# A rebuilt opening and an earlier first product with the values, in a two-layer attention kernel on one core

### What is the reference?

```python
def layer0(x, wq, bq, wk, bk, wv, bv, wp, bp):          # x: (4, 32, 32, 128)
    q, k, v = x @ wq + bq, x @ wk + bk, x @ wv + bv
    attn = softmax((q @ k^T) * 128 ** -0.5)             # 1024 x 1024 for each image
    return (attn @ v) @ wp + bp + x

def layer1(x, gamma, beta, w_qkv, b_qkv, scale, w_out, b_out):
    h = group_norm(x, gamma, beta, groups=32, eps=1e-3)
    q, v, k = split(h @ w_qkv + b_qkv, 3)
    attn = softmax(scale * (q @ k^T))
    return (attn @ v) @ w_out + b_out + x
```

### What was edited?

- Loads: `wk` goes first on the sync queue, ahead of both halves of the first image; `bq` lands in a spare column of the folded weights.
- Opening: the order becomes the weights' transposes, `M`, a one-column product `f` (the bias of `q`), the transpose of the first x tile alone, the other three tiles of its half, the queries of the first tile, the second half of the image, `u`. Zero products stand at three places: six ahead of the weights' transposes, two ahead of `M`, two ahead of the first x tile. `u` becomes one product instead of three.
- The queries of tiles 1 to 3 move from ahead of the scores of step 0 to behind them; the row products and their sums are made for tile 0 alone first.
- The split of the first image's values moves on GpSimd from steps 3 and 4 into the opening.
- The product of the first four tiles with the values stands in steps 4 to 7 instead of 6 to 9, in two halves of 256 columns: tiles 0 and 1 in steps 4 and 5, tiles 2 and 3 in steps 6 and 7. Its finish stays at step 10.
- The output transpose of the last group but one goes to the free bank `scores1` instead of `aux`.

The diff, cut to its core (helpers, semaphores and the same new column slice in the other engines' readers are left out):

```diff
...
     CHUNKS = N // COLS
-    WARM_UP = 7
+    WARM_UP = {("wT", 0, 0): 6, ("M", 0, 0): 2, ("xT", 0, 0): 2}
     PER = COLS // P
...
     groups = [(m, PER) for m in range(0, SLOTS - PER, PER)] + [(SLOTS - PER, PER // 2), (SLOTS - PER // 2, PER // 2)]
+    EARLY = 2 + LAG
     pv_at, finish_at = {}, []
...
         for i in range(len(cuts) - 1):
-            pv_at[start + i] = (g, range(cuts[i], cuts[i + 1]))
+            if g:
+                pv_at[start + i] = (g, range(cuts[i], cuts[i + 1]), 0, tiles)
+            else:
+                half, keys = i // 2, i % 2
+                pv_at[EARLY + i] = (g, range(PER * keys, PER * (keys + 1)), 2 * half, 2)
         finish_at.append(start + len(cuts) - 1)
...
 
-    for i, use in enumerate([("wT", 0, 0), ("xT", 0, 0), ("M", 0, 0), ("xT", 0, 1), ("u", 0, 0), ("q", 0, 0),
-                              ("q", 0, 2)]):
+    for i, use in enumerate([("wT", 0, 0), ("M", 0, 0), ("f", 0, 0), ("xT", 0, 0), ("xT", 0, 2), ("q", 0, 0),
+                              ("xT", 0, 1), ("u", 0, 0)]):
         put(-1, i, *use)
+    put(0, 0, "q", 0, 2)
     put(TILES + 4, 0, "wT", 1, 0)
...
         fold_at = at + 4 + last_input
-        put(at, 0, "q", s, 1)
+        put(at, int(first), "q", s, 1)
         if s < B:
-            values_at[at + 3 * first], values_at[at + 3 + first] = (s, 0), (s, 1)
+            if s:
+                values_at[at], values_at[at + 3] = (s, 0), (s, 1)
         else:
...
     bank_of = dict.fromkeys(aux_number, "aux")
-    bank_of |= {("xT", 0, 0): "pT0", ("xT", 0, 1): "pT1", ("M", 0, 0): "y", ("u", 0, 0): "scores1", ("q", 0, 1): "pT0",
-                ("q", 0, 2): "y"}
+    bank_of |= {("o", len(groups) - 2, 0): "scores1", ("xT", 0, 0): "scores0", ("xT", 0, 2): "pT0", ("xT", 0, 1): "pT1", ("M", 0, 0): "y", ("f", 0, 0): "scores1",
+                ("u", 0, 0): "scores1", ("q", 0, 1): "y"}
     in_bank = {name: [aux_at[k] for k in aux_order if bank_of[aux_at[k]] == name] for name in bank_of.values()}
...
                     if b >= 2:
-                        sp.wait_ge(*freed(("xT", b - 2, c)))
+                        sp.wait_ge(*freed(("xT", b - 2, 2 if b == 2 and c == 0 else c)))
                         sp.wait_ge(v_lo_ready, (b - 2) * CHUNKS + c + 1)
-                        sp.wait_ge(dots_ready, (b - 2) * CHUNKS + c + 1)
+                        sp.wait_ge(dots_ready, (b - 2) * CHUNKS + c + 2)
                     sp.dma_start(x_in[b % 2][:, rows, :], x_tok[b, :, rows, :]).then_inc(x_ready[b][c], 16)
-                    if b == 0 and c == 0:
-                        sp.dma_start(w_in[0][:, 1, :], wk).then_inc(k_in, 16)
-
+
+            sp.dma_start(w_in[0][:, 1, :], wk).then_inc(k_in, 16)
             load_image(0)
...
 
-            def row_products(s, c):
+            def row_products(s, c, a=0, b=PER):
 
                 if s:
-                    pool.wait_ge(c_ready, (s - 1) * CHUNKS + c + 1)
+                    pool.wait_ge(c_ready, (s - 1) * CHUNKS + c + 2)
                 pool.wait_ge(x_ready[s][c], 16)
-                nc.gpsimd.tensor_tensor(dots[c][:, :, :P], x_in[s % 2][:, PER * c:PER * (c + 1), :],
-                                        u0[:, None, :P].broadcast_to([P, PER, P]), ALU.mult).then_inc(dots_ready, 1)
+                nc.gpsimd.tensor_tensor(dots[c][:, a:b, :P], x_in[s % 2][:, PER * c + a:PER * c + b, :],
+                                        u0[:, None, :P].broadcast_to([P, b - a, P]), ALU.mult).then_inc(dots_ready, 1)
 
             pool.wait_ge(ident_ready, 1)
-            pool.wait_ge(qk_bias_in, 16 * 2)
+            pool.wait_ge(qk_bias_in, 16)
             nc.gpsimd.tensor_scalar(bk_rows[:], ident[:], 0.0, b_in[0][:, WK[0]:WK[0] + 1], ALU.mult, ALU.add
                                     ).then_inc(bk_rows_ready, 1)
             pool.wait_ge(*freed(("u", 0, 0)))
             for c in range(CHUNKS):
                 nc.gpsimd.tensor_copy(dots[c][:, :, P], u0[:, P:P + 1].broadcast_to([P, PER])).then_inc(const_ready, 1)
-                row_products(0, c)
+                if c == 0:
+                    row_products(0, 0, 0, 1)
+                row_products(0, c, c == 0)
+
+            def split_values(s, c):
+
+                rows = slice(PER * c, PER * (c + 1))
+                if s >= 2:
+                    pool.wait_ge(y_ready, CHUNKS * (s - 1))
+                pool.wait_ge(x_ready[s][c], 16)
+                nc.gpsimd.tensor_copy(v_hi[s % 2][:, rows, :], x_in[s % 2][:, rows, :]).then_inc(v_hi_ready, 1)
+                pool.wait_ge(v_hi_ready, s * CHUNKS + c + 1)
+                nc.gpsimd.tensor_tensor(v_lo[s % 2][:, rows, :], x_in[s % 2][:, rows, :],
+                                        v_hi[s % 2][:, rows, :].bitcast(F32), ALU.subtract).then_inc(v_lo_ready, 1)
+
+            for c in range(CHUNKS):
+                split_values(0, c)
             nc.gpsimd.memset(ones[:], 1.0).then_inc(ones_ready, 1)
...
             act.dma_start(w_in[0][:, 0, :], wq).then_inc(q_in, 16)
-            for i, b in enumerate((bq, bk)):
-                act.dma_start(b_in[0][:, i:i + 1], column(b)).then_inc(qk_bias_in, 16)
+            act.dma_start(wqkT[0][:, 0, P:P + 1], column(bq)).then_inc(q_bias_in, 16)
+            act.dma_start(b_in[0][:, 1:2], column(bk)).then_inc(qk_bias_in, 16)
             nc.scalar.preload_act_table(ACT.Exp)
...
                     else:
-                        act.wait_ge(fb_ready, 1)
+                        act.wait_ge(*freed(("f", 0, 0)))
                     bias = fb[:, j:j + 1] if l else fb0[:]
...
+                    dve.wait_ge(aux_ready, u + 1)
+                    nc.vector.tensor_scalar(fb0[:], row[:, 0:1], -factor, None, ALU.mult).then_inc(freed(use)[0], 1)
                 elif kind == "M":
...
 
-            def sum_products(s, c):
-
-                k = s * CHUNKS + c
+            def sum_products(s, c, a=0, b=PER):
+
+                first = (s * CHUNKS + c) * PER
                 dve.wait_ge(const_ready, c + 1)
-                dve.wait_ge(dots_ready, k + 1)
-                nc.vector.tensor_reduce(c_all[:, k * PER:(k + 1) * PER], dots[c][:], AX.X, ALU.add
+                dve.wait_ge(dots_ready, s * CHUNKS + c + 1 + (b == PER))
+                nc.vector.tensor_reduce(c_all[:, first + a:first + b], dots[c][:, a:b, :], AX.X, ALU.add
                                         ).then_inc(c_ready, 1)
...
             first_uses = dict(uses(-1, 0))
-            for use in (("wT", 0, 0), ("M", 0, 0), ("xT", 0, 0), ("xT", 0, 1), ("q", 0, 0), ("q", 0, 2)):
+            for use in (("wT", 0, 0), ("M", 0, 0), ("f", 0, 0), ("xT", 0, 0), ("xT", 0, 2), ("q", 0, 0), ("xT", 0, 1)):
                 read_aux(use, first_uses[use])
-            sum_products(0, 0)
+            sum_products(0, 0, 0, 1)
             for n in range(END):
...
+                    sum_products(0, 0, 1)
+                if n == 2:
+                    read_aux(("q", 0, 1), aux_number["q", 0, 1])
+                if n == 3:
                     sum_products(0, 1)
                 if n - 1 in dots_at:
                     sum_products(*dots_at[n - 1])
                 for use, u in uses(n, 1):
-                    read_aux(use, u)
+                    if use != ("q", 0, 1):
+                        read_aux(use, u)
 
...
                 if kind == "xT":
-                    pe.wait_ge(x_ready[b][c], 16)
-                    for i in range(PER):
-                        last = nc.tensor.transpose(tiles[:, i, :], x_in[j][:, PER * c + i, :], ident[:])
+                    pe.wait_ge(x_ready[b][c % 2], 16)
+                    part = part_cols(s, c)
+                    for i, t in enumerate(range(part.start // P, part.stop // P)):
+                        last = nc.tensor.transpose(tiles[:, i, :], x_in[j][:, t, :], ident[:])
                 elif kind == "o":
+                    if bank_of[use] == "scores1":
+                        pe.wait_ge(max_ready, SLOTS)
                     pe.wait_ge(*summed(s))
...
                     last = nc.tensor.matmul(tiles[:, 0, :], wqkT[0][:, 0, :P], wqkT[0][:, 1, :P], start=True, stop=True)
+                elif kind == "f":
+                    pe.wait_ge(q_bias_in, 16)
+                    last = nc.tensor.matmul(row[:, 0:1], wqkT[0][:, 1, :P], wqkT[0][:, 0, P:P + 1], start=True, stop=True)
                 elif kind == "u":
                     pe.wait_ge(bk_rows_ready, 1)
-                    nc.tensor.matmul(tiles[:, 0, :], bk_rows[:], wqkT[0][:, 0, :P], start=True, stop=True)
-                    nc.tensor.matmul(tiles[:, 1, 0:1], bk_rows[:], b_in[0][:, WQ[0]:WQ[0] + 1], start=True, stop=True)
-                    last = nc.tensor.matmul(tiles[:, 1, 1:2], wqkT[0][:, 1, :P], b_in[0][:, WQ[0]:WQ[0] + 1],
-                                            start=True, stop=True)
+                    last = nc.tensor.matmul(row[:, :P + 1], bk_rows[:], wqkT[0][:, 0, :P + 1], start=True, stop=True)
                 elif kind == "fold":
...
                     i = 1 + j if l else 0
```

(66 more changed lines are left out.)

### What does the profiler show before the change?

How to read it: one execution, slowest core, us unless ns; L and a number is a source line. 1 busy time by engine, 2 the same in 40 slices (tenths; PEclk the granted TensorE clock), 3 DMA queues, 4 the chain that set the end, 5 groups by cost and what they waited for, 6 DMA issues and landing times.

```text
span 281.3 us, 4513 instructions
## 1 busy us (share of the span) xinstructions
PE 277.0 (98%) x1575; PEld 236.0 (84%) x1575; DVE 228.8 (81%) x422; ACT 178.2 (63%) x331; POOL 83.3 (30%) x131
## 2 busy tenths in 40 slices
PE   8999999999999999999999999999999999999995
PEld 8788888888888888887888888888888888888894
DVE  1899978798887998988887998869688687869962
ACT  3698666756856765675656847467566657566641
POOL 1878406705265055801102015410100101010000
PEclk9999999999999999999999999999999999999999
DMA  6211221110010100102010010111202121011212
GB/s 177 47 40 26 51 36 41 38 35 5 0 41 0 37 4 0 39 2 37 0 40 0 4 34 3 36 41 24 52 0 40 38 40 39 10 27 40 57 31 64
DMA packets 12613, 8.97 MB, mean 32 GB/s; under 512 B 2672, under 2 KB 11632, under 8 KB 12592
## 3 DMA queue, kind: packets, MB, share of 16 engines
q0 software_dynamic: 1680, 3.96, 6.7%
q1 hardware_dynamic: 10480, 4.66, 6.1%
q10 hardware_dynamic: 432, 0.07, 0.1%
HBM read 6.56 MB, written 2.13 MB: 31 GB/s over the span
## 4 chain that ended last, share of the span: by engine, by line
PE 98%; ACT 0%; issue 0%; DVE 0%
PE scores L982 32%; PE y L1025 31%; PE pT L1000 20%; PE aux L945 4%; PE aux L929 3%; PE aux L924 2%; PE aux L860 1%; PE scores L950 1%; PE scores L1025 1%; PE aux L854 1%; PE pT L854 0%; PE aux L917 0%; PE aux L889 0%; ACT o_tok L579 0%; PE pT L945 0%; PE y L945 0%
## 5 line engine op out<-in xcount | busy, mean ns | idle before, releaser
L806 DVE TENSOR_SCALAR_CACHE_REDUCE nscores<-scores,c_all 128x1024 f32<-128x1024 f32 x64 | 82.0, 1281 | 23.3 <-PE scores L982 22.9
L634 ACT ACTIVATE pT_hi<-pT 128x512 fp32r<-128x512 f32 x128 | 69.3, 595 | 25.3 <-PE pT L1000 24.4
L820 DVE TENSOR_TENSOR pT_lo<-pT,pT_hi 128x512 fp32r<-128x512 f32 x128 | 81.9, 682 | 2.8 <-ACT pT_hi L634 2.6
L640 ACT ACTIVATE probs<-nscores,neg_max 128x1024 f32<-128x1024 f32 x64 | 74.0, 1156 | 1.6 <-DVE nscores L806 1.4
L1000 PE MATMUL pT<-ident,probs 128*128 128x128 f32 x512 | 66.7, 273 | 0.0
L1000 PEld LDWEIGHTS pT<-ident,probs 128*128 128x128 f32 x512 | 59.0, 142 | 5.6 <-issue 0.6
L1025 PE MATMUL y<-pT_hi,v_hi 128*128 128x512 f32 (+1 forms) x128 | 54.5, 426 | 0.0
L982 PE MATMUL scores<-r_hi,q_hi 128*128 128x512 f32 x128 | 51.7, 404 | 0.0
L982 PE MATMUL scores<-r_lo,q_hi 128*128 128x512 f32 x128 | 50.7, 396 | 0.0
L982 PE MATMUL scores<-r_hi,q_lo 128*128 128x512 f32 x128 | 50.2, 394 | 0.0
L1025 PE MATMUL y<-pT_lo,v_hi 128*128 128x512 f32 (+1 forms) x128 | 49.5, 386 | 0.0
(11 more groups left out here) (161 smaller groups left out, 290.5 us busy)
## 6 DMA issues: line engine op xcount, KB each, us to landing
inv_all<-inv_rows POOLq DMA_DIRECT2D x15, 256.0 KB, 4.2
x_in<-in_x_dram SPq DMA_DIRECT2D x8, 256.0 KB, 3.2
out_dram<-o_tok SPq DMA_DIRECT2D x7, 256.0 KB, 2.4
out_dram<-o_tok SPq DMA_DIRECT2D x2, 128.0 KB, 1.8
inv_rows<-inv_sum POOLq DMA_DIRECT2D x15, 2.0 KB, 8.3
w_in<-in_L_conv_w_qkv_dram SPq DMA_DIRECT2D x1, 192.0 KB, 3.1
w_in<-in_L_conv_wq_dram ACTq DMA_DIRECT2D x1, 64.0 KB, 2.8
w_in<-in_L_conv_wk_dram SPq DMA_DIRECT2D x1, 64.0 KB, 3.0
```

What stands on the lines that cost most here:

```text
L634: nc.scalar.activation(pT_hi[g % 2][:, PER * half:PER * (half + 1), P * q:P * (q + 1)], pT[half][:], ACT.Copy).then_inc(pT_hi_ready[half], 1)
L640: nc.scalar.activation(probs[n % PBUFS][:], nscores[n % 2][:], ACT.Exp, scale=-1.0, bias=neg_max[:, n:n + 1], accum_out=row_sum[:, n:n + 1 ...
L806: nc.vector.tensor_scalar(nscores[n % 2][:], scores[n % 2][:], c_all[:, n:n + 1], None, ALU.subtract, ALU.min, accum_out=neg_max[:, n:n + ...
L820: nc.vector.tensor_tensor(pT_lo[g % 2][:, rows, cols], pT[half][:], pT_hi[g % 2][:, rows, cols].bitcast(F32), ALU.subtract).then_inc(pT_lo ...
```

### How long did it take before?

| | |
|---|---|
| median of 3 runs | 282.75 us (282.43 to 283.01) |
| profiled execution | 283.09 us, span of the trace 281.3 us |
| TensorE (PE) busy | 277.0 us, 98% |
| VectorE (DVE) busy | 228.8 us, 81% |
| ScalarE (ACT) busy | 178.2 us, 63% |
| GpSimd (POOL) busy | 83.3 us, 30% |
| granted TensorE clock, mean of the span | 1.00 |
| chain that ended last | PE 98% |

### Did it help?

Change in run time: +0.64%.

The changed kernel takes 284.31 us (median of 6, 284.09 to 285.04) against 282.65 us for the kernel before on the same chip (median of 6, 282.41 to 283.01): 1.0064 times as long, 95% interval 1.005 to 1.0077, so 1.66 us slower. The profiled execution took 284.37 us with a span of 282.6 us. TensorE is busy for 277.8 us, 0.8 more than before, and still 98% of the span.

What follows compares the result with a forecast made beforehand. The prediction took TensorE, busy for 98% of the span, to bound the kernel. Its terms, +0.3 (opening), -0.35 (waits filled) and -0.1 (end), summed to about -0.15 us: 282.6 us, range 281.8 to 283.4.

Steps and rivals of the forecast that it cites:

- the opening: Kernel start: first scores some 0.2 us earlier, queries of tiles 1 to 3 lengthening the next step about 0.6; counted +0.3 us.
- waits of steps 2 to 5: Steps 2 to 5: the earlier product with the values fills small waits, some 0.4 us in all; 0.35 us taken back.
- nothing at steps 8 and 9: Steps 8 and 9, without such products: VectorE has about as much work as TensorE, two score buffers cover that; nothing counted.
- -0.1 at the end: Last output transpose: waited 0.47 us for ScalarE, but its rows are ready only just before; gain of 0.1 us.
- case for a slower kernel: Second tile's scores 0.8 us late by queries and zero products; early products only move VectorE's backlog: 283.4 us; slower, chance 0.27.
- Forecast for the weights' transposes: Opening: with the load of wk issued first, the weights' transposes start about 0.5 us earlier than 4.36 us.

### Why was the prediction wrong?

Forecast were 282.6 us, range 281.8 to 283.4, and no change as the likeliest case; measured were 284.31 us against 282.65, outside the range. The sum was +0.3 us for the opening, -0.35 for waits of steps 2 to 5 that the early products would fill, nothing at steps 8 and 9, and -0.1 at the end. Its case for a slower kernel, 283.4 us, had the second tile's scores 0.8 us late, by the queries behind the first scores and by the zero products; that part came about, and the late read of a bank, below, was not in it.

**The main cause.** Two losses on TensorE's path. The new opening begins step 1 about 1.0 us later: at 11.03, 11.06 and 11.54 us in the traces of three kernels with it unaltered (the change, the change with the first group's product read in step 8, and the new opening alone; mean 11.21), at 9.94, 10.18 and 10.53 us in those of three with the old one (mean 10.22). And the bank of the first group's products is read too late, which makes step 10 take 5.51 us instead of 4.79. With 0.1 us between these two places that is 1.8 us by the traces, against 1.66 us measured. The times tell the same: on the old opening the early products took 282.68 us with that bank read in step 8 and 283.31 with the late read, 0.63 us more; the new opening on top, which is the change, took 284.31, 1.00 us more again. By the ratios to the kernel before, which ran beside each, these are 0.7 and 1.2 us.

**The step that failed: nothing was counted where the early products leave a gap.** The argument was that steps 8 and 9, left without products with the values, have a light load on TensorE and about the same on VectorE, and that two score buffers cover it. Steps 8 and 9 themselves did run without a wait, in 2.90 and 2.68 us. The wait stands one step later: the first group's products ended by step 8, but ScalarE and VectorE still read them in step 10, in the order of their programs behind the exponentials of step 9, and TensorE cannot put the second group's into the bank until then. Before, TensorE filled steps 8 and 9 with products and came to that place 0.8 us after the bank was free. On the kernel before, the early products alone took 283.31 us, and 282.68 with the read moved to step 8: the late read costs 0.63 us, and is the whole cost of the early products. In the change itself the trace shows the same with the read moved (step 10 in 4.89 us instead of 5.51, and 283.54 us for that execution against 284.37), while the median (284.35 us, ratio 1.0049 against 1.0064 for the whole change, intervals overlapping) leaves it unproven there.

**The opening: the mechanism was right, its size was not.** The earlier weights, the queries behind the first scores and the zero products were all named, and taken as +0.3 us (their sizes, 0.2 us gained and 0.6 lost, make +0.4); it was +1.0. Step 0 takes 3.17 us instead of 2.20 since the queries of tiles 1 to 3 (0.53 us, from 9.60 to 10.13) now lie in it, and besides, TensorE waits three times there, for the high and the low part of the image's second half, and for the high part of those queries, some 0.4 us in all. Such waits were left out of the sum. Nor had these queries delayed the first scores before: they stood where TensorE had to wait for ScalarE's high part of the first tile's queries anyway, and 0.20 us of that wait were still left:

```profile
7.91 0.37 ACT L607 ACTIVATE q_hi<-aux,fb 128x128 fp32r<-128x128 f32 x1 [0.29 <-PE aux L945]
...
8.32 0.19 PEld L982 LDWEIGHTS scores<-r_hi,q_hi 128*128 128x128 f32 x1 [0.20 <-ACT q_hi L607]
```

With the queries back ahead, the change took 283.83 us instead of 284.31, and step 0 took 2.10 us. Without the two zero products ahead of the first x tile it took 283.73 us, and step 0 began 0.40 us earlier, so these products filled no wait and only delayed what stood behind them. The intervals of both ratios (1.0021 to 1.0046 and 1.002 to 1.0045) lie below that of the change (1.005 to 1.0077); the two repairs together were not run. Forecast for the weights' transposes was a start 0.5 us earlier; it was 0.74 (3.62 us instead of 4.36), of which 0.44 were left at the first scores. Not all of it is the load of wk: in the two other traces with the old opening these transposes started at 4.19 and 4.21, right behind seven zero products, where the new opening has six.

**The waits that the early products fill: right in kind, wrong in size.** Counted were 0.35 us; with the old opening the early products shorten steps 1 to 10 by 0.15 to 0.23 us (28.19 and 28.11 us against 28.34). With the new opening they fill far more. By the chain that ended last, the reason is that this opening moves the low part of the queries and the row sums on VectorE from steps 0 and 1 into steps 2 and 3, where VectorE binds; no run put these back alone. With the new opening alone the kernel took 285.34 us, and steps 1 to 10 took 29.60 us; with the early products in them 28.42. The prediction's slower case named a backlog of VectorE that the early products only move. There was one, and the early products hid nearly all of it: with them steps 1 to 10 take 28.42 us, against 28.34 before the change. The Trainium skill ("Perfetto Trace Analysis", section "Optimization Strategy") says that where the busiest engine changes over time it may pay to interleave the stretches. These runs agree: the early products, work of TensorE, save 1.2 us where they stand in a stretch that VectorE binds, and 0.15 to 0.23 us in the stretch of the old opening, where TensorE hardly waits.

**The end: the reason was right, its size was not.** The last output transposes now wait for VectorE's sum, 0.45 us, instead of for ScalarE, 0.47; forecast was a gain of 0.1, since the rows that they read are ready only just before. They start 0.95 us after the last product with the values instead of 0.97.

### What carries over to other kernels?

When work of a busy engine is moved ahead, move ahead what empties its bank as well; a reader that keeps its old place in another engine's program turns the move into a wait later, at the next writer of that bank. What is put behind the first result to bring it forward is on the path of the second: take the time of the first two steps together, waits included. Filler products belong only where the engine would wait anyway; here two of them in front of the first x tile's transpose, which did not need the time, cost 0.4 us.

### What did the runs show of the hardware?

Openings of the same order begin step 1 up to 0.6 us apart from one execution to the next, and TensorE's own pace is part of it. The first image's transposes stand right behind the weights' in the kernel before and in the one with the early products alone; the weight loads of four of them took, in these two traces in this order:

```profile
4.63 0.87 PEld L854 LDWEIGHTS pT<-ident,x_in 128*128 128x128 f32 x4
```

```profile
4.38 0.47 PEld L865 LDWEIGHTS pT<-ident,x_in 128*128 128x128 f32 x4
```

That is 0.22 us each against 0.12, near a factor of two, while the granted clock reads 1.00, the level of 2.4 GHz, in both stretches. TensorE had run zero products almost without a gap since 1.1 us in both. Step 1 began at 10.53 and 9.94 us. The change with the queries ahead, without and with the read in step 8, shows it too: its opening is the same in both, and M begins at 4.98 us in both, but the weight loads of the two zero products ahead of the first x tile took, in this order,

```profile
5.44 0.53 PEld L986 LDWEIGHTS scores<-warm 128*128 128x128 f32 x4
```

```profile
5.79 0.71 PEld L987 LDWEIGHTS scores<-warm 128*128 128x128 f32 x4
```

and step 0 began at 8.34 and 8.87 us. So the doubling of the pace comes at another moment in each execution; that it also makes the spread of the times (283.02 to 283.98 us for the early products alone) was not tested. The Trainium skill ("TensorE: Matmul & The Clock Gate", section "Part 1: The HAM clock gate (the "warmup" mystery)") says that the same kernel runs a different number of products at the low rate from run to run; these traces, of kernels alike in their openings, agree. For a change that acts in the first ten microseconds this means that one trace of each kernel can misjudge it by half a microsecond: the single pair of traces gave 0.53 us for the opening, three of each 1.0.
